# An adaLN block with a state-space scan and a mixture of experts: a new order of prologue, first chunk, step and end, with the convolution's taps on TensorE

## The diff under test

Four diagonal matrices with the taps' weights are made on ScalarE, and the convolution is four accumulated fp32 matmuls on TensorE. The prologue stores the rows of B and C ahead of the small copies, takes the step sizes without a wait for the rows, and loads ScalarE's tables at other places. In chunk 0 each of the 16 products is a group of its own, with no add on GpSimd. The splits of w1 and w3 go from VectorE to ScalarE (high parts) and GpSimd (low parts). The load of w2 stands behind the spreads of step 0. The two gate diagonals have one buffer, not two. All tables of half-slots are new, those of the steady step and those of the last two chunks. The diff, cut to its core:

```diff
-Z_AT = (15, 17, 18, 21, 24, 26, 28, 30, 32, 34, 38, 42, 44)
-S_AT = (17, 18, 19, 34, 36, 37, 39, 41, 43, 45, 47, 49, 51)
-G_AT = (0, 0, 35, 37, 39, 41, 43, 45, 47, 49, 51, 53, 55)
-Z_END = (16, 18, 20, 22, 23, 25, 26, 28, 29, 30, 31, 32, 33)
-S_LATE = (17, 19, 21, 23, 24, 32, 33, 34, 35, 36, 37, 38, 39)
-G_LATE = (0, 0, 31, 32, 33, 34, 35, 36, 37, 38, 39, 40, 41)
-S_END = (17, 19, 21, 23, 24, 25, 26, 28, 29, 30, 31, 32, 33)
-G_END = (0, 0, 23, 25, 26, 27, 28, 29, 30, 31, 32, 33, 34)
+SINGLE = [(n,) for n in range(NS)]
+Z_AT = (15, 17, 19, 21, 24, 26, 27, 30, 32, 35, 38, 42, 44)
+S_AT = (19, 18, 21, 35, 33, 37, 36, 38, 45, 46, 46, 49, 47)
+G_AT = (29, 27, 35, 37, 39, 41, 44, 45, 47, 49, 52, 53, 55)
+Z_LATE = (15, 15, 17, 19, 23, 25, 27, 30, 31, 32, 35, 36, 39)
+S_LATE = (14, 20, 18, 26, 22, 29, 30, 37, 31, 37, 35, 37, 40)
+G_LATE = (25, 26, 31, 32, 33, 34, 35, 36, 37, 38, 39, 41, 41)
+Z_LAST = (18, 18, 19, 21, 23, 24, 24, 27, 28, 29, 30, 31, 36)
+S_LAST = (17, 17, 18, 21, 23, 24, 26, 28, 28, 33, 29, 35, 38)
+G_LAST = (18, 19, 23, 25, 26, 27, 28, 29, 30, 33, 35, 37, 37)
+AHEAD = dict(x_stats=3)
+PREP = dict(xn1=1, xn1_t=3, h_t=3, conv_1=6, conv_2=6, conv_silu=8, bc=10, rows=11, sizes=12, ends=18, softplus=21,
+            miss=23, log=24, base=24, l_zero=25, dt=26, decay_1=27, decay_2=28, decay_3=30, decay_4=30, decay_5=31)
+SCAN = dict(decay_end=10, gates=5, x2_start=19)
+SUMS = (24, 24, 31, 31, 35)
+FIRST_START = 2
+FIRST_SUMS = tuple(2 * n + 3 for n in range(NS))
+HEAD = dict(x2_stats=4, x2_out=6, xn2=8, xn2_t=9, h2=10, mask=11, low=9, high=12, logits=11, n_max=12, route_exp=24,
+            route_1=24, route_2=25, route_3=28, route_5=31, route_t=31, route_out=32, weight=34, bias=32, out_1=57,
+            out_sum=60, out_2=62)
...
+def groups(k):
+    return GROUPS if k else SINGLE
...
@@ sync
+            save_rows(0)
+            for i in range(PAIRS):
+                spread(0, i)
             sp.wait_ge(selp, 2)
...
-            save_rows(0)
-            for i in range(PAIRS):
-                spread(0, i)
-            rows(w2_sb[:, 0:JR, :], w2.rearrange("e h d -> (e h) d").rearrange("(k p) d -> p k d", p=P), w2_in)
...
@@ gpsimd
+            def split_low(q):
+                lo, part, whole = ((w1_lo, w1_m, w1_all), (w3_lo, w3_m, w3_all))[q]
+                pool.wait_ge(whi_ready, q + 1)
+                pool.tensor_tensor(lo[:, :], whole, part, ALU.subtract).then_inc(wsplit_ready, 1)
...
@@ scalar
-            def first_tap(k):
...
-                act.activation(misc[:, :], h_t[:, k % 2, 0:CH], ACT.Identity, scale=convw_sb[:, 0:1])\
-                   .then_inc(tap0_ready, 1)
+            def tap_weights():
+                act.wait_ge(al_in, 32)
+                act.wait_ge(id_set, 1)
+                for t in range(TAPS):
+                    ac = act.activation(conv_diag[:, t, :], ident[:, :], ACT.Identity, scale=convw_sb[:, t:t + 1])
+                ac.then_inc(taps_set, 1)
...
             conv_silu(0)
+            load_table(ACT.Exp)
+            act.activation(a_exp[:, :], alog_sb[:, :], ACT.Exp).then_inc(aexp_ready, 1)
             copy_rows(0)
             softplus_ends(0)
             softplus_exp(0)
-            act.activation(a_exp[:, :], alog_sb[:, :], ACT.Exp).then_inc(aexp_ready, 1)
             softplus_log(0)
+            load_table(ACT.Exp)
...
+            def split_high(q):
+                hi, part = ((w1_hi, w1_m), (w3_hi, w3_m))[q]
+                act.wait_ge(whi_ready, q + 1)
+                act.activation(hi[:, :], part, ACT.Copy).then_inc(wsplit_ready, 1)
...
@@ tensor
+            def convolve(k, first, end):
+                if first == 0:
+                    pe.wait_ge(ht_ready, k + 1)
+                    pe.wait_ge(taps_set, 1)
...
+                for t in range(first, end):
+                    mm = pe.matmul(misc[:, :], conv_diag[:, t, :], h_t[:, k % 2, t:t + CH],
+                                   start=(t == 0), stop=(t == TAPS - 1))
+                if end == TAPS:
+                    mm.then_inc(conv_ready, 1)
...
             def step_sizes(k):
-                pe.wait_ge(rows_ready, k + 1)
+                if k:
+                    pe.wait_ge(rows_ready, k + 1)
+                else:
+                    pe.wait_ge(xc_ready, 1)
...
             mm.then_inc(mod_ps, 1)
+            convolve(0, 0, TAPS)
             bc_proj(0)
...
@@ vector
-            def convolve(k, t):
...
-                dve.scalar_tensor_tensor(misc[:, :], h[:, t:t + CH], convw_sb[:, t:t + 1], misc[:, :],
-                                         ALU.mult, ALU.add).then_inc(conv_step if t < TAPS - 1 else conv_ready, 1)
...
-            def split_weights(q):
...
-                dve.tensor_copy(hi[:, :], part)
-                dve.tensor_tensor(lo[:, :], whole, part, ALU.subtract).then_inc(wsplit_ready, 1)
```

## The program it belongs to

```python
mod = (silu(c) @ wmod).reshape(4, 6, 1, -1)         # sa, ca, ga, sb, cb, gb
ga, gb = [(2 * (g >= 0) - 1) * maximum(abs(g), 0.25) for g in (ga, gb)]
h = layernorm(x) * (1 + ca) + sa
# the state-space layer
xc = silu(causal_depthwise_conv(h, conv_w, 4 taps) + conv_b)
dt = softplus(xc @ x_proj_dt_w.T @ dt_proj_w.T + dt_proj_b)
B, C = xc @ B_proj_w.T, xc @ C_proj_w.T             # 16 states
dA = exp(dt[..., None] * -exp(A_log)); dBx = dt[..., None] * B[:, :, None, :] * xc[..., None]
state = dA_t * state + dBx_t; y_t = sum over the states of state * C_t       # a scan over 1024 steps
x = x + ga * (y + D_param * xc)
# the mixture: 8 experts of width 176, 2 chosen for each token, and one shared expert
h = layernorm(x) * (1 + cb) + sb
scores = softmax(h @ gate_w.T); rw = scores of the top 2 of scores + gate_b, else 0
expert(h) = silu((h @ w1 + b1) * (h @ w3 + b3)) @ w2 + b2
out = x + gb * (sum_e rw_e * expert_e(h) + shared_expert(h))
```

## The kernel as it stood

| what | us |
|---|---|
| median of 3 runs | 562.46 |
| the profiled execution, its own time | 562.29 |
| its span in the profile | 560.4 |
| TensorE busy | 431.0 (77%) |
| VectorE busy | 447.4 (80%) |
| ScalarE busy | 365.3 (65%) |
| GpSimd busy | 373.5 (67%) |
| first scan starts at | 34.4 |
| last scan starts at | 486.5 |

### Profiler output for the unedited kernel

The page is one execution under the profiler, slowest core; times in us unless marked ns, Lnnn a source line. Parts: engine busy times, 40 slices in busy tenths (PEclk is TensorE's granted clock), DMA queues, the critical chain, the costliest instruction groups (busy, mean ns, idle before and its releaser), DMA issues.

```text
span 560.4 us, 6426 instructions
## 1 busy us (share of the span) xinstructions
PE 431.0 (77%) x1634; PEld 245.1 (44%) x1634; DVE 447.4 (80%) x847; ACT 365.3 (65%) x625; POOL 373.5 (67%) x415
## 2 busy tenths in 40 slices
PE   4202414968799879988898889888989898997997
PEld 3000313644455534555464536354545445643543
DVE  2569989699988999798979997999799987753442
ACT  3592547389656976598667966797579545245443
POOL 2639898975699659864997689768985796411000
PEclk9999855699899999997899999999999999899999
DMA  7075674554345534444244434453444351000000
GB/s 205 7 267 176 196 213 174 185 171 156 114 150 180 160 153 151 138 166 153 112 167 158 176 144 151 154 166 115 158 178 148 130 175 64 19 2 19 0 1 19
DMA packets 32328, 75.24 MB, mean 134 GB/s; under 512 B 3268, under 2 KB 15508, under 8 KB 32292
## 3 DMA queue, kind: packets, MB, share of 16 engines
q1 hardware_dynamic: 31916, 74.81, 39.7%
q10 hardware_dynamic: 376, 0.03, 0.1%
HBM read 72.16 MB, written 2.62 MB: 133 GB/s over the span
## 4 chain that ended last, share of the span: by engine, by line
PE 33%; ACT 20%; issue 12%; POOL 10%; DVE 9%; DVEq 0%; POOLq 0%; ACTq 0%
ACT decay L610 8%; PE y_bank L848 8%; PE x_bank L781 4%; ACT L557 3%; ACT work L618 3%; PE p_bank L816 3%; DVE h_s L1095 3%; PE r_bank L836 3%; PE p_bank L820 3%; ACT xn L551 2%; PE p_bank L824 2%; PE p_bank L817 2%; POOL r L445 2%; PE p_bank L825 2%; PE p_bank L826 2%
## 5 line engine op out<-in xcount | busy, mean ns | idle before, releaser
L498 POOL TENSOR_TENSOR hc<-h_s,c_all 128x512 f32<-128x512 f32 x88 | 115.3, 1310 | 28.1 <-DVE h_s L1095 28.1
L502 POOL TENSOR_TENSOR acc<-acc,hc 128x512 f32<-128x512 f32 x88 | 113.3, 1288 | 6.9
L1104 DVE SCALAR_TENSOR_TENSOR work<-p_bank,vec,work 128x512 f32<-128x512 f32 (+1 forms) x104 | 77.2, 743 | 45.8 <-ACT work L618 43.3
L848 PE MATMUL y_bank<-work,w_sb 128*128 128x512 f32 (+1 forms) x208 | 113.4, 636 | 0.0
L618 ACT ACTIVATE work<-p_bank,vec 128x512 f32<-128x512 f32 (+1 forms) x104 | 70.7, 679 | 64.4 <-PE p_bank L820 63.9
L1084 DVE TENSOR_TENSOR in_bank<-u_bank,b_all 128x512 f32<-128x512 f32 x128 | 88.3, 690 | 5.8 <-DMA b_all<-bc_scratch 4.6
L610 ACT ACTIVATE decay<-dt_sb,a_neg 128x512 f32<-128x512 f32 x128 | 81.4, 712 | 14.3 <-DVE dt_sb L1011 14.3
L1095 DVE TENSOR_TENSOR_SCAN h_s<-decay,carry,in_bank 128x512 f32<-128x512 f32 x64 | 81.5, 1274 | 0.7
L816 PE MATMUL p_bank<-h_hi,w_hi 128*128 128x512 f32 (+1 forms) x104 | 63.1, 607 | 20.6 <-ACT work L618 20.2
L1095 DVE TENSOR_TENSOR_SCAN h_s<-decay,in_bank 128x512 f32<-128x512 f32 x64 | 77.7, 1215 | 0.9
L1113 DVE TENSOR_TENSOR work<-r_bank,work 128x512 f32<-128x512 f32 x70 | 47.6, 680 | 24.4 <-issue 12.0
(11 more groups left out here) (151 smaller groups left out, 677.5 us busy)
## 6 DMA issues: line engine op xcount, KB each, us to landing
b_all<-bc_scratch SPq DMA_DIRECT2D x64, 512.0 KB, 4.1
c_all<-bc_scratch SPq DMA_DIRECT2D x64, 512.0 KB, 3.9
x_sb<-in_L_attn_x_dram SPq DMA_DIRECT2D x8, 256.0 KB, 4.6
out_dram<-v SPq DMA_DIRECT2D x8, 256.0 KB, 2.4
work<-in_L_ffn_w_dram SPq DMA_DIRECT2D x2, 704.0 KB, 5.2
w_sb<-in_L_ffn_w_dram SPq DMA_DIRECT2D x1, 704.0 KB, 9.7
bc_scratch<-bc_rows SPq DMA_DIRECT2D x8, 64.0 KB, 4.3
decay<-in_L_wmod_dram SPq DMA_DIRECT2D x1, 384.0 KB, 3.7
```

The costliest lines, as they stand in the source:

```text
L498: pool.tensor_tensor(hc[:, t % 2, :], h, c_all[:, slot(k, n), :], ALU.mult).then_inc(cmul, 1)
L502: pool.tensor_tensor(a, a, hc[:, t % 2, :], ALU.add).then_inc(acc_step, 1)
L848: pe.matmul(y_bank[:, :], w2_sb[0:m, j, :], hg[0:m, slot_of(k, q), :], start=first, stop=last)\
L1104: dve.scalar_tensor_tensor(z_sb[0:m, g % ZRING, :], p1_bank[0:m, :], vec[0:m, B1 + j:B1 + j + 1], u3[0:m, g % 2, :], ALU.add, ALU.mult).th ...
```

## Timing with the edit

New time over old: 0.9546, so faster.

The new kernel takes 539.21 us (median of 4 runs, 537.86 to 539.96) beside 562.52 us before. The ratio on record is 0.9546, 95% interval 0.9505 to 0.9587; the quotient of the two medians, 0.9586, lies at the upper end of that interval. The forecast was 545 us (531 to 557).

The account below looks back on a forecast made before the run. The prediction took a serial chain to bound the prologue, VectorE the first chunk, and no full engine the later chunks. It summed 562.5 - 3 (prologue) - 8 (first chunk) - 3.5 (steps) - 3 (end) = 545 us, range 531 to 557.

Parts of the forecast that it names:

- The first chunk: First chunk: VectorE sets the time, busy 54.72 of 57.70 us; about 8 us come off.
- the credit: First chunk: about 8 us off as weight splits and one chunk's three taps leave VectorE; GpSimd also loses eleven adds.
- The prologue: Before the first scan: earlier row stores and two hidden table loads, against costlier, later taps, take 3 us off net.
- a term mis-sized: Prologue: four fp32 tap products at about 2.04 us each replace 3 us of serial ScalarE and VectorE work.
- The steady steps: Seven later steps: VectorE's relief turns mostly into TensorE waits; 0.5 us off each, 3 to 4 us in all.
- the price of the taps: Steady steps: the taps add roughly 4 us to TensorE in each, bringing it to about 54 of 58.3 us.
- The rival: Steady steps: TensorE becomes the bound, each of seven grows by 3 us, ending at about 570 us; slower given 0.07.
- The end: Last steps, without convolution, TensorE working 58.77 of 63.60 us: the new order takes perhaps 3 us off.

## Review

### Why the forecast held, and which of its steps did not

**The main cause.** The kernel is 23.3 us faster by the medians, where 17.5 were forecast, and the new kernel is 23.5 us shorter in the profile. Half of that, 11.77 us, comes off the first chunk (54.28 to 42.51 us). The largest single reason there is that GpSimd no longer adds the products of chunk 0 into groups. With the groups put back into the new kernel the first chunk grew by 10.6 us and the kernel by about 11 us; with the single sums alone in the kernel before, the first chunk fell by 6.0 us and the kernel by 5.6 us (ratio 0.99, 0.9861 to 0.9938). The two sizes differ because two engines were nearly full. In the kernel before, VectorE was busy for 46.95 of 54.28 us, and GpSimd for 41.54 of the 46.06 us from its first product on; with GpSimd relieved alone, VectorE's 42.78 us of work and 5.0 us of wait nearly fill the 48.32 us that remain. The new kernel also takes the splits off VectorE and stores the rows early, so there the relief of GpSimd shows in full, and the adds would come on top of 7.1 us of low parts on GpSimd.

**The first chunk was forecast right in size, with half of its bound.** The prediction took VectorE alone for what set its time, and credited 8 us to the splits and taps that leave VectorE, with the removed adds as a help. Prologue and first chunk together were to give 11 us and gave 11.85. VectorE was indeed nearly full: the stretch of 57.70 us in which the prediction read its 54.72 us runs 7.8 us into the next chunk's scans, yet from the first scan to those scans too it was busy for 47.06 of 49.84 us. Relieving it alone, however, would have gained little: the new kernel with only the groups put back needs 53.15 us for the first chunk, 1.1 us less than the kernel before. Putting the splits back on VectorE cost the first chunk 1.6 us, which the kernel's own time does not resolve. The step that failed is the credit: most of the gain needed GpSimd's adds to go, and that the sum came out is in part luck. The adds held VectorE in two ways. It waited for GpSimd's results (1.8 us ahead of the step sizes in the kernel before; 14.7 us in two places, nearly all of it for GpSimd, with the groups put back into the new kernel), and its short instructions stretched while GpSimd's ran (a cast of 24 x 128 from 0.19 to 1.23 us). With the adds gone alone from the kernel before, the wait fell to nothing and VectorE's busy time by 4.2 us. The Trainium skill, "SBUF — State Buffer", section "Who interferes with whom", states that a VectorE instruction with two inputs in SBUF contends with a GpSimd instruction that reads SBUF. The Trainium skill, "SBUF — State Buffer", section "Summary: rules for kernel authors", states that the second of such a pair to issue is blocked until the first finishes. The trace agrees: a subtraction that began 0.03 us behind a GpSimd product ended 0.14 us behind it, after 1.37 us, and takes 0.28 us where it does not run beside such a product.

**The prologue: right in size, with a term mis-sized.** Four taps on TensorE were priced at 2.04 us each; all four took 5.40 us, and the two products behind them 1.04 and 1.13 us, where they had taken 1.92 and 2.04. The 5.40 us are a lucky execution: in three other kernels with the same taps ahead of the first scan they took 5.75, 6.24 and 6.62 us. The first scan input no longer waits 4.56 us for the spread rows, and the first scan starts 4.6 us earlier, where 3 us were forecast. The early store, to which the forecast gave this, is enough for it: with the taps back on ScalarE and VectorE and the store early the first scan started at 29.6 and 29.7 us in two kernels. But it is not needed for most of it: with the taps on TensorE and the store late again the wait was 0.92 us and the first scan started at 31.57 us. There the traces show an earlier chain. Without taps in its prologue VectorE takes the statistics of chunk 1 at 12.43 us, not at 15.19, GpSimd comes to the selectors at 18.16, not at 21.05, and their copies, which stand ahead of the late store, run at 22.29, not at 25.18. The prediction had the taps' move only as a cost there.

**The steady steps: the price of the taps was right, the source of the gain was not.** The prediction gave 3.5 us for the steps behind the first, as a small remainder of VectorE's relief by the taps. The four taps took 3.60 us on TensorE in a step, where roughly 4 were priced. But the steps gave 8.1 us (3.23 for the second step, 4.90 for the five behind it), which is most of what the forecast lacks. The relief did turn to nothing: with the taps back on ScalarE and VectorE, and chunk 1's taps placed where VectorE need not wait, the kernel took 540.10 us, a ratio of 0.9574 beside 0.9546 with overlapping intervals, and its five steps took 287.88 us beside 289.23. So the gain in the five steps is not the taps'. What every kernel with the new order has in common is the new tables of half-slots: their five steps take 287.9 to 289.6 us, where the two kernels with the old tables take 294.1 and 295.3. That the tables are the cause is argued from this, not shown: no run has the old tables with the rest of the new kernel, and which entries of the tables do it was not tried.

**Was TensorE the danger?** The rival was that the taps, standing in front of the expert products, would stretch every step by 3 us. TensorE did get fuller, 271.84 us against 256.92 over the five steps, and the steps got shorter all the same. With the taps away from TensorE again it was busy for 256.66 of 287.88 us, and the step was hardly shorter. So TensorE's sum of work does not set the step. That the order in which the chains between engines are served does, is argued and not shown.

**The end.** 3 us were forecast for the last chunk's new order, 3.5 came (131.53 to 128.01 us). No run takes the end apart; that it is the order of the last two chunks is argued from the fact that the kernels with the new tables have an end of 127.2 to 129.6 us, and the old kernel with the single sums alone 131.6 us. By that spread the gain is 2 to 4 us.

### What to carry to other kernels

When two engines that feed each other are both nearly full in a stretch, relieving one shows only part of its worth: ask for the second bound before pricing the first, and test the part alone and taken away. A first or last stretch in which TensorE has room (12.55 us busy of 54.28 here) is a place to move sums to, even at more instructions. And an in-order engine pays for a badly placed wait far more than for the work: three taps of 2.2 us cost about 10 us in one slot and about 1 us in another of the same chunk.

### What was not expected of the hardware

The same four fp32 taps took 5.40 us in the prologue and 3.60 us in a steady step, and in the prologue the two products that follow them ran in about half the time that they had taken in the kernel before. The record's granted clock was 1.00, the upper of the two levels, 2.4 GHz, in both prologues up to that point (TensorE busy for 3.77 of 6.00 us from 12 us on in the kernel before, for 5.30 of 5.30 in the new one), so the record of the clock does not show what the durations do. In the new kernel the taps' matmuls start 0.85 us apart up to 17.45 us, and 0.43 us apart behind it, as in a steady step.

The split of a 128 x 1584 low part took 1.80 us on VectorE and 3.54 on GpSimd, the high part's cast 0.96 us on VectorE and 1.51 on ScalarE. So the move made 5.5 us of VectorE's work into 10.1 us on the two others, and it still cost nothing: with the splits back on VectorE the first chunk was 1.6 us longer, not shorter. ScalarE and GpSimd had the room, at 30.67 and 32.17 us of 42.51.
